# Spiking layers with the normalisation inside and two PSUM buffers for y; causal zeroing in the heads moved to GpSimd

### What is the reference?

```python
def _L1_ffn_ref(x, W_fc, W_proj):            # spiking layer, F = 1024
    h = jnp.square(jax.nn.relu(jnp.einsum('bsd,fd->bsf', x, W_fc)))
    y = jnp.einsum('bsf,df->bsd', h, W_proj)
    def step(mem, _):
        reset = spike_fn(mem - 1.0)          # spike_fn(u) = u > 0
        mem_new = 0.9 * mem + y - reset * 1.0
        return mem_new, spike_fn(mem_new - 1.0)
    _, spks = jax.lax.scan(step, jnp.zeros_like(y), None, length=5)
    return jnp.sum(spks, axis=0) / 5

def _L1_attn_ref(h, Wqvk, Wo):               # 16 heads of 16, causal
    ...
    scores = jnp.einsum('bshi,bthi->bsth', q, k) + mask   # -inf where t > s
    weights = jax.nn.softmax(scores / math.sqrt(d), axis=2)
    return jnp.einsum('bsth,bthi->bshi', weights, v).reshape(b, s, d) @ Wo

x = x + 0.5 * _L1_ffn_ref(_layernorm(x), W_fc, W_proj)
x = x + _L1_attn_ref(_layernorm(x), Wqvk, Wo)
x = x + 0.5 * _L1_ffn_ref(_layernorm(x), W_fc, W_proj)
```

### What was edited?

In the spiking layers `stage_norm` is gone; `stage_spikes` computes the statistics in three parts, and normalises, transposes and splits the four tiles of a group between the neuron steps of the group two before it. TensorE runs the first products of feature f+2 before the second products of f, across group borders. y has two PSUM buffers of two banks; the decay steps read y there. The last group is cut in two halves, all loops are unrolled, and the weights are rounded by ScalarE and split by GpSimd in halves. In the heads the four mask products go; GpSimd zeroes the later keys in the exponentials, and the value products wait for it. The plan of the heads counts no time for the mask.

```diff
-def stage_norm(nc, core, stage, x1, x2, weights):
...
+    groups = [(t, TT) for t in range(0, T - TT, TT)] + [(T - TT, TT // 2), (T - TT // 2, TT // 2)]
...
+    PARTS = ((0, TT), (TT, 2 * TT), (2 * TT, T))
...
-        hp = [s.ps(f"hp{f}", [P, N]) for f in range(HT)]
-        yp = s.ps("yp", [P, TT, N])
+        hp = [s.ps(f"hp{f}", [P, N]) for f in range(UT)]
+        trp = s.ps("trp", [P, N])
+        yp = [s.ps(f"yp{k}", [P, TT, D]) for k in range(2)]
...
+            def down(g, f):
...
+                if f == 0 and g >= 2:
+                    pe.wait_ge(neuron, (g - 2) * L + Y_READ)
+                pe.wait_ge(h_split, n + 1)
...
+            for t in range(TT):
+                transposes(t)
+            up(0, 0)
+            up(0, 1)
+            for g in range(G):
+                for f in range(FT):
+                    if f == 0:
+                        up(g, 2)
+                        up(g, 3)
+                    elif 2 <= f < FT - 2:
+                        up(g, f + 2)
+                        if g + 1 < G and f - 2 < groups[g + 1][1]:
+                            transposes(groups[g + 1][0] + f - 2)
+                    elif f >= FT - 2 and g + 1 < G:
+                        up(g + 1, f - FT + 2)
+                    down(g, f)
...
             def copy_y(g):
-
-                act.wait_ge(h_used, g * FT + FT + HT)
-                act.wait_ge(y_free, g + 1)
-                act.activation(y[:, :, :], yp[:, :, 0:D], ACT.Copy).then_inc(y_ready, 1)
...
+                act.wait_ge(h_used, (g + 1) * FT)
+                if g:
+                    act.wait_ge(neuron, (g - 1) * L + 3)
+                tiles = groups[g][1]
+                act.activation(y[:, 0:tiles, :], yp[g % 2][:, 0:tiles, :], ACT.Copy).then_inc(y_ready, 1)
...
+            def decay(k):
+                return lambda g: dve.scalar_tensor_tensor(out=part(leak, g), in0=part(mem if k > 1 else y, g), scalar=BETA,
+                                                          in1=part(yp[g % 2], g), op0=ALU.mult, op1=ALU.add)
...
+            stats_of(dve, x, *PARTS[0], ln, 0)
+            for t in range(TT):
+                normalise(t)
+            for t in range(TT):
+                rest(t)
...
+            for g in range(G):
+                done = 0
+                for k in range(TT):
+                    if g:
+                        neuron_steps(g - 1, done, 3 + 2 * k)
+                        done = 3 + 2 * k
+                    if g + 1 < G and k < groups[g + 1][1]:
+                        rest(groups[g + 1][0] + k)
+                        normalise(groups[g + 1][0] + k + TT)
+                if g:
+                    neuron_steps(g - 1, done, L)
+            neuron_steps(G - 1, 0, L)
...
-            pe += 100 + 230 * cols / N + (110 if kt >= TG * g else 0)
+            pe += 100 + 230 * cols / N
...
+            def hide(pair, i, lo):
+
+                pool.wait_ge(m["exp_done"], pair * (2 * NS) + 2 * i + 5)
+                pool.sem_inc(m["exp_seen"], 1)
+                tile = p[i % P_RING][:, :, lo:lo + P]
+                pool.affine_select(tile, tile, [[0, 2], [1, P]], ALU.is_ge, 0.0, base=0,
+                                   channel_multiplier=-1).then_inc(m["hidden"], 1)
...
                 for i, items in enumerate(at):
+                    g, kt = steps[i]
+                    if kt >= TG * g:
+                        hide(pair, i, low(g, kt))
                     for item in here(items, has_prev, has_next):
...
-                if diagonal:
-                    for half in range(2):
-                        for h in range(2):
-                            b = 64 * h
-                            mm = pe.matmul(bank[h][:, lo:lo + P], ident[b:b + 64, half, :], hide_kq[b:b + 64, half, :],
-                                           start=False, stop=(half == 1))
-                            if half == 1:
-                                mm.then_inc(m["s_ready"], 1)
...
                 pe.wait_ge(m["exp_done"], pair * (2 * NS) + 2 * i + 5)
+                if kt >= TG * g:
+                    pe.wait_ge(m["hidden"], n * TG + kt - TG * g + 1)
...
-                        stage_norm(nc, core, f"norm{n}", x1, x2, weights)
```

More of the change, by code:

```diff
@@ L666, in _, with stats_of, std_of @@
                                          op0=ALU.mult, op1=ALU.add).then_inc(added, 1)
+def stats_of(dve, x, lo, hi, ln, part):
+    raw, tmp, step = ln["raw"], ln["tmp"], ln["step"]
+    at = slice(lo, hi)
+    for t in range(lo, hi):
+        dve.bn_stats(raw[:, t, :], x[:, t, :]).then_inc(ln["raw_done"], 1)
+    mean_sum, mean_diff, dev_sum, diff_sq = (tmp[:, k, at] for k in range(4))
+    dve.wait_ge(ln["raw_done"], hi)
+    dve.tensor_tensor(mean_sum, raw[:, at, 1], raw[:, at, 4], ALU.add).then_inc(step, 1)
+    dve.tensor_tensor(mean_diff, raw[:, at, 1], raw[:, at, 4], ALU.subtract).then_inc(step, 1)
+    dve.tensor_tensor(dev_sum, raw[:, at, 2], raw[:, at, 5], ALU.add).then_inc(step, 1)
+    dve.wait_ge(step, part * 5 + 3)
+    dve.tensor_scalar(ln["mean"][:, at], mean_sum, 0.5, None, ALU.mult).then_inc(step, 1)
+    dve.scalar_tensor_tensor(out=diff_sq, in0=mean_diff, scalar=0.25, in1=mean_diff,
+                             op0=ALU.mult, op1=ALU.mult).then_inc(step, 1)
+    dve.wait_ge(step, part * 5 + 5)
+    dve.scalar_tensor_tensor(out=ln["var"][:, at], in0=dev_sum, scalar=1.0 / D, in1=diff_sq,
+                             op0=ALU.mult, op1=ALU.add).then_inc(ln["var_done"], 1)
+    dve.wait_ge(ln["std_done"], part + 1)
+    dve.reciprocal(ln["rstd"][:, at], ln["std"][:, at]).then_inc(ln["rstd_done"], 1)
+    dve.wait_ge(ln["rstd_done"], part + 1)
+def std_of(act, lo, hi, ln, part, eps_col):
+    act.wait_ge(ln["var_done"], part + 1)
+    act.activation(ln["std"][:, lo:hi], ln["var"][:, lo:hi], ACT.Sqrt, bias=eps_col).then_inc(ln["std_done"], 1)
 def stage_spikes(nc, core, stage, x1, x2, fc, pj, out_dram=None):
@@ L676, in stage_spikes @@
     FT = F // P
-    HT = 4
+    HT, UT = 4, 3
     TT = 4
-    G = T // TT
     N = TT * P
+    groups = [(t, TT) for t in range(0, T - TT, TT)] + [(T - TT, TT // 2), (T - TT // 2, TT // 2)]
+    G = len(groups)
     L = 2 + 3 * (STEPS - 1)
+    Y_READ = L - 3
+    PARTS = ((0, TT), (TT, 2 * TT), (2 * TT, T))
     with ExitStack() as ctx:
         s = Scope(nc, ctx, stage)
-        (fc1, fc2), (pj1, pj2) = fc[2:], pj[2:]
+        ln = stats_buffers(s, T)
+        xn = s.sb("xn", [P, TT, D])
         r = s.sb("r", [P, 2, N])
@@ L687, in stage_spikes @@
         h1, h2 = s.sb("h1", [P, HT, N], F32R), s.sb("h2", [P, HT, N], F32R)
-        y, mem, leak, spk = s.sb("y", [P, TT, D]), s.sb("mem", [P, TT, D]), s.sb("leak", [P, TT, D]), s.sb("spk", [P, TT, D])
-        hp = [s.ps(f"hp{f}", [P, N]) for f in range(HT)]
-        yp = s.ps("yp", [P, TT, N])
+        y, mem, leak, spk = (s.sb(n, [P, TT, D]) for n in ("y", "mem", "leak", "spk"))
+        hp = [s.ps(f"hp{f}", [P, N]) for f in range(UT)]
+        trp = s.ps("trp", [P, N])
+        yp = [s.ps(f"yp{k}", [P, TT, D]) for k in range(2)]
@@ L691, in stage_spikes @@
+        weights_in = [s.sem(f"weights_in{n}") for n in range(4)]
+        cast_done, split_done = s.sem("cast_done"), s.sem("split_done")
+        xn_ready, tr_done, x1_done, x2_done = (s.sem(n) for n in ("xn_ready", "tr_done", "x1_done", "x2_done"))
         hp_ready, relu_done, act_done, h_split = (s.sem(n) for n in ("hp_ready", "relu_done", "act_done", "h_split"))
-        h_used, yp_ready, y_ready, y_free, neuron = (s.sem(n) for n in ("h_used", "yp_ready", "y_ready", "y_free", "neuron"))
-        stored = s.sem("stored")
+        h_used, y_ready, neuron, stored = s.sem("h_used"), s.sem("y_ready"), s.sem("neuron"), s.sem("stored")
@@ L694, in stage_spikes, with turned @@
         block = ctx.enter_context(nc.Block())
-        if out_dram is not None:
-            @block.sync
-            def _(sp):
+        halves = []
+        for (raw, src, first, second), c in ((fc, DC), (pj, 1)):
+            for half in range(2):
+                halves.append(tuple(w.rearrange("p (c n) -> p c n", c=c)[:, :, half * (DC * F // c // 2):(half + 1) * (DC * F // c // 2)]
+                                    for w in (raw[:, :], src, first[:, :], second[:, :])))
+        def turned(t):
+            return [trp, *hp][t][:, 0:DC * P] if t < TT else trp[:, 0:DC * P]
@@ L699, in _ @@
+        @block.sync
+        def _(sp):
+            for n, (raw, src, _, _) in enumerate(halves):
+                sp.dma_start(raw, src).then_inc(weights_in[n], 16)
+            if out_dram is not None:
                 ov = out_dram.rearrange("(t p) d -> p t d", p=P)
-                with sp.Fori(0, G) as g:
+                for g, (at, tiles) in enumerate(groups):
                     sp.wait_ge(neuron, g * L + L)
-                    sp.dma_start(ov[:, bass.ts(g, TT), :], x[:, bass.ts(g, TT), :]).then_inc(stored, 16)
+                    sp.dma_start(ov[:, at:at + tiles, :], x[:, at:at + tiles, :]).then_inc(stored, 16)
@@ L706, in _ @@
```

(196 more changed lines are left out.)

11 lines of the change are left out of this document (removed).

### Where does the old version spend its time?

The page is one execution under the profiler, slowest core; times in us unless marked ns, Lnnn a source line. Parts: engine busy times, 40 slices in busy tenths (PEclk is TensorE's granted clock), DMA queues, the critical chain, the costliest instruction groups (busy, mean ns, idle before and its releaser), DMA issues. The chain is left out here.

```text
span 3791.1 us, 73263 instructions
## 1 busy us (share of the span) xinstructions
PE 3320.7 (88%) x26777; PEld 2143.9 (57%) x26777; DVE 2441.4 (64%) x3453; ACT 1991.2 (53%) x3904; POOL 1050.3 (28%) x848
## 2 busy tenths in 40 slices
PE   4999889995999809858399999999999999999786
PEld 3899789994899707745133434443334343435575
DVE  6333345546343346884478888888788888882688
ACT  2355422222355405532067777777677778776453
POOL 1666533312665564630100000000000000000464
PEclk8999989996999958989589999999999999999798
DMA  5355410000355430004110100000000000000000
GB/s 197 116 172 173 149 31 25 23 3 24 119 176 172 135 98 1 0 14 176 34 27 10 26 11 23 15 22 15 19 19 15 23 15 23 2 2 4 28 17 22
DMA packets 121526, 206.04 MB, mean 54 GB/s; under 512 B 18832, under 2 KB 76048, under 8 KB 120720
## 3 DMA queue, kind: packets, MB, share of 16 engines
q1 hardware_dynamic: 108944, 168.56, 13.8%
q0 software_dynamic: 12288, 33.57, 2.8%
HBM read 127.61 MB, written 73.92 MB: 53 GB/s over the span
## 5 line engine op out<-in xcount | busy, mean ns | idle before, releaser
L1838 DVE TENSOR_REDUCE soft4h_top<-soft4h_ap 128x2 f32<-128x1024 f32 (+3 forms) x1152 | 1270.1, 1133 | 254.0 <-PE soft4h_ap L1650 164.6
L1796 ACT ACTIVATE soft4h_p<-soft4h_st 128x512 f32<-128x512 f32 (+3 forms) x2304 | 1173.8, 560 | 376.7 <-PE soft4h_st L1713 196.4
L1713 PE MATMUL soft4h_st<-soft4h_qs,soft4h_ks 50*128 50x512 f32 (+3 forms) x2304 | 785.8, 442 | 3.1 <-issue 3.1
L1650 PE MATMUL soft4h_ap<-soft4h_ks,soft4h_qs 48*128 48x512 f32 (+3 forms) x2304 | 721.8, 446 | 67.4 <-DMA soft4h_ks<-soft_qk_parts 42.2
L1745 PE MATMUL soft4h_op<-soft4h_p,soft4h_vh 128*17 128x256 f32 (+1 forms) x8704 | 711.1, 381 | 8.8 <-ACT soft4h_op_sb L1806 7.3
L1713 PEld LDWEIGHTS soft4h_st<-soft4h_qs,soft4h_ks 50*128 50x128 f32 x2304 | 340.4, 186 | 489.5 <-ACT soft4h_p L1796 361.3
L637 DVE TENSOR_TENSOR experts_h<-experts_h 128x512 fp32r<-128x512 f32 x248 | 212.0, 868 | 403.7 <-ACT experts_h L611 403.7
L1650 PEld LDWEIGHTS soft4h_ap<-soft4h_ks,soft4h_qs 48*128 48x128 f32 x2304 | 319.6, 190 | 126.4 <-DVE soft4h_top L1838 74.1
L558 PE MATMUL experts_yp<-moe_first,experts_h 128*128 128x256 f32 x1984 | 366.0, 283 | 0.0
L775 POOL TENSOR_TENSOR spikes_h<-spikes_h 128x512 fp32r<-128x512 f32 x128 | 267.1, 2112 | 217.8 <-ACT spikes_h L757 217.8
L1745 PEld LDWEIGHTS soft4h_op<-soft4h_p,soft4h_vh 128*17 128x17 f32 x8704 | 151.6, 95 | 293.0 <-ACT soft4h_p L1796 148.8
(11 more groups left out here) (238 smaller groups left out, 5002.4 us busy)
## 6 DMA issues: line engine op xcount, KB each, us to landing
moe_raw<-in_up SPq DMA_DIRECT2D x48, 512.0 KB, 3.6
moe_raw<-in_dn SPq DMA_DIRECT2D x48, 512.0 KB, 5.9
experts_xr<-slots_x SPq DMA_DIRECT2D x46, 512.0 KB, 4.5
slots_y<-moe_xn SPq DMA_DIRECT2D x46, 512.0 KB
soft_qk_parts<-soft4p_parts SPq DMA_DIRECT2D x32, 512.0 KB, 2.7
soft4h_qs<-soft_qk_parts SPq DMA_DIRECT2D x384, 32.0 KB
slots_x<-route_blank SPq DMA_DIRECT2D x23, 512.0 KB, 13.7
soft4h_ks<-soft_qk_parts SPq DMA_DIRECT2D x128, 64.0 KB
```

What stands on the lines that cost most here:

```text
L1650: return pe.matmul(ap[slot][:, h, 0:width], qs[k][b:b + KA, t * P:(t + 1) * P], ks[k][b:b + KA, c * N:c * N + width], start=True, stop=c ! ...
L1713: mm = pe.matmul(bank[h][:, lo:N], ks[k][b:b + KS, kt * P:(kt + 1) * P], qs[k][b:b + KS, g * N + lo:(g + 1) * N], start=True, stop=not dia ...
L1796: act.activation(p[i % P_RING][:, h, lo:N], st[(2 * i + h) % ST_RING][:, lo:N], ACT.Exp, scale=SCALE).then_inc(m["exp_done"], 1)
L1838: dve.reduce_max(top[g % 2][:, :, t % TG, c:c + 1], ap[slot][:, :, 0:width], AX_X).then_inc(m["a_free"], 1)
```

### How fast was the old version?

| what | before |
|---|---|
| median of 3 runs | 3792.78 us |
| profiled execution: its own time, span | 3793.0 us, 3791.1 us |
| granted TensorE clock, mean | 0.933 of full |
| PE busy | 3320.7 us, 88% |
| DVE busy | 2441.4 us, 64% |
| ACT busy | 1991.2 us, 53% |
| POOL busy | 1050.3 us, 28% |
| first spiking layer | about 1400 to 1681 us of the span |
| heads | about 1740 to 3464 us |
| second spiking layer | about 3508 us to the end |

### What was predicted before the run?

VectorE's chain, slowed by GpSimd, was to bound the spiking stages at about 25 us a group, close to TensorE's 24.5. 3793 us less 88 in both spiking stages and 12 in the heads gave 3693 us, range 3635 to 3745.

### Faster or slower?

Faster: a run takes 2.7% less time than it did.

The kernel takes 3697.84 us (median, 3689.38 to 3700.46) against 3799.94 us for the kernel before beside it: a ratio of 0.9727 (95% interval 0.9691 to 0.9763), 102 us less. The profiled execution has a span of 3698.7 us at a mean granted clock of 0.935.

A forecast was written before the change was run, and what follows sets the result against it.

The forecast's parts named there:

- 88 us from the spiking layers: Both spiking stages: 236 us against 284, 44 us saved in each with the next stage's start allowed for.
- 12 us from the heads: Heads: the part kept of at most 54 us, since the values then wait for GpSimd, which starts after the exponentials.
- VectorE carries the period: Spiking stages: VectorE's chain sets each group's period, about 25 us, close to TensorE's 24.5.
- The slowing of VectorE and GpSimd by each other: Spiking stages: steps of 1.23 us alone take nearly 2 us beside GpSimd, whose subtraction has a mean of 2.1.
- 0.21 us for the mask of a diagonal step: Heads: each diagonal step loses the mask products, 0.21 us from the first of them to the next values.
- at most 54 us: Heads: upper limit of the gain from leaving out the mask products in 256 diagonal steps.
- The layer was put at 236 us: Each spiking stage: 39 us to the first y, seven groups of 25 and two half groups of 11, against 284.
- The first products: Start of a spiking stage: products start once four tiles are normalised, at 11 us instead of 46.
- two groups and two halves: End of a spiking stage: the last of its seven groups of 25 us, then two half groups of 11.
- Normalising and splitting four tiles: Spiking stages, within the group period of about 25 us: some 3.3 us for four tiles.
- The decays that read y in PSUM: Spiking stages, VectorE's chain: the four decays reading PSUM are not slowed by GpSimd; steps alone take 1.23 us.
- two times 11 us: End of a spiking stage: the halved last group counted as two half groups of 11 us each.

### Why was the prediction right in sum and wrong in two steps?

The forecast was 3693 us, the measured median 3697.84 us. 88 us from the spiking layers and 12 us from the heads stood against 70 and 17 us in the traces; 5 us more lie outside these stages, and the medians differ by 10 us more than the two profiled executions. That the sum came within 5 us is in part luck, as its misses were of opposite sign.

**The main cause.** With the normalisation inside, products start 6.5 us into each layer and not 41.8 us, and the first y is copied after 42.4 us instead of 66.6 us: 24 of the 35 us that each layer gains. Another 8 us come after the sixth y, and the period of a group hardly changes, from 27.9 to 27.3 us. But the early start is not the only way to this gain. With the normalisation put back in front and the products still two ahead, the kernel took 3692.2 us, because the period fell to 22.5 us; with the normalisation inside and the products in the old order it took 3704.05 us. Either half brings nearly the whole, and as the splits stand, together they bring no more. Both of these runs kept the two y buffers; what these give alone is not shown.

**The first step that failed: "VectorE carries the period", at 25 us.** The slowing of VectorE and GpSimd by each other was taken for the limit. It was no limit: with the next group's transposes and splits moved forward, the period fell to 24.0 us at the same neuron steps, and the kernel to 3665.34 us. What held it was an order of work. The next group's four transposes and splits come late, the last split behind nine neuron steps, and TensorE, which needs it for the next group's first product, waits 1.77 us and then loses 1.55 us at the 1.2 GHz level. 24.0 + 1.77 + 1.55 = 27.3 us. The forecast priced every engine's load and did not follow which step of one engine the next product of another hangs on.

**The second step that failed: 0.21 us for the mask of a diagonal step.** In the heads the forecast took this for each of 256 steps, at most 54 us, and kept 12 us of it for fear that the values wait for GpSimd. 17 us came, so the 12 us were near for a wrong reason. GpSimd took back next to nothing: with no zeroing at all the heads took 1593.6 us against 1595.1. It was the 54 us that were not there: with neither mask products nor zeroing the heads are 18.5 us shorter than with the mask products (1612.1 us), 0.07 us a step, and TensorE's busy time falls by 20.3 us. The 0.21 us were the time between two starts in one step. Why so little of it is gained is not shown. TensorE's weight loads for scores stand longer for ScalarE's exponentials, 392.0 us against 361.3 before, and those for the maxima for VectorE, 90.4 us against 74.1, but weight loads overlap the products, and no run took these waits away.

**The sizes.** The layer was put at 236 us and took 244.9. The first products came at 6.5 us, not 11, but the first y at 42.4 us, not 39; five periods took 11.5 us more than at 25 us each; and the end behind the sixth y took 66 us, not the 72 us of two groups and two halves. Normalising and splitting four tiles was put at 3.3 us and took 5.0: a tile's normalising took 0.84 us in the mean, and 0.41 us at the start of the layer, where GpSimd did not run. The decays that read y in PSUM were taken as unslowed, and were: 1.216 us in the mean and 1.22 us even beside GpSimd's subtraction, against 1.462 us for the count, which reads two tiles from SBUF and took up to 2.2 us. The Trainium skill, page "SBUF — State Buffer", section "Who interferes with whom", says that a VectorE instruction with two SBUF inputs contends with a GpSimd instruction that reads SBUF, and one with a single SBUF input outside the two-port modes does not; the trace agrees, with these two numbers.

**The halved last group** was counted at two times 11 us. It has no gain of its own: VectorE is behind when it comes, and with a whole last group the layer ended 2.1 us sooner after the sixth y.

### What carries over to other kernels?

When work is moved into the gaps of another stage, follow the one result that the bottleneck engine needs next, and ask behind how many steps of the in-order engines it stands: here the place of four small transposes and splits cost 3.3 us in each group. Two changes that each remove a wait need not add; try each alone before keeping both. A halved last piece can pay only if the engine behind it is idle when the piece arrives; here it was not. And the time between two starts in one step is not yet what the step loses when the work goes: 0.21 us were read for the mask, 0.07 us came of leaving it out.

### What did the runs show of the hardware?

The same idle time of 1.76 us on TensorE was followed by a fall of the granted clock to 0.50 in some periods and by none in others of the same run; the fall cost 1.55 us. As changed, all five periods of the first layer were 27.3 us; with a whole last group four of them were 25.8 us and one was 27.3. What decides it the runs do not show.

The same code of the heads took 1590.4 to 1614.2 us in five traces, with the granted clock of the stretch between 0.98 and 0.96. A gain of a few microseconds there is not to be read from one trace against another of a different clock.
